# Two short waited memsets behind each third gather of the fourth attention layer of a graph network

### What is the reference?

```python
z = jnp.einsum('nd,hdf->nhf', h, W)
a_src, a_dst = (att[:, :F], att[:, F:])
es = jnp.einsum('nhf,hf->nh', z, a_src)
ed = jnp.einsum('nhf,hf->nh', z, a_dst)
e = jax.nn.leaky_relu(es[src] + ed[dst], SLOPE)
e = jnp.where(e == 0.0, NEG, e)
m = jax.ops.segment_max(e, dst, num_segments=N)
ex = jnp.exp(e - m[dst])
denom = jax.ops.segment_sum(ex, dst, num_segments=N)
alpha = ex / safe                       # safe: denom[dst], or 1 where it is 0
out = jax.ops.segment_sum(alpha[:, :, None] * z[src], dst, num_segments=N)
```

### What does the change do?

The last argument of `gather_rows` in the fourth layer's loop goes from its default of 0 to 3.

```diff
                     elif n >= 8:
                         e.wait_ge(*att.onehot.at(n // 4 - 1))
-                    gather_rows(e, Gt[:, n // 2 % GB], ZTAB, n, v_in.sem(n // 2))
+                    gather_rows(e, Gt[:, n // 2 % GB], ZTAB, n, v_in.sem(n // 2), 3)
```

### What did one profiled run look like?

One profiled execution on the slowest core, in us unless ns is written; L12 is line 12 of the kernel. 1 busy time (PEld: TensorE's weight loads), 2 busy tenths in 40 slices (PEclk: granted clock), 3 DMA queues, 4 the chain that ended last, 5 costly groups with the idle time before them and its releaser, 6 DMA issues.

```text
span 4772.1 us, 74946 instructions
## 1 busy us (share of the span) xinstructions
PE 3715.6 (78%) x19152; PEld 2466.2 (52%) x19152; DVE 3210.1 (67%) x8314; ACT 2670.3 (56%) x8902; POOL 2713.6 (57%) x3273
## 2 busy tenths in 40 slices
PE   6878999836499999969566767678999956666665
PEld 2346666635244444559345555555555545455454
DVE  9975777453489999875778888743333446666754
ACT  6855777523288888745246777732333335565522
POOL 5777777777788888317167777530000047777244
PEclk9988999859599999989789998888999977777778
DMA  3023333525233333333456666510000024434344
GB/s 134 22 57 92 92 91 91 86 64 142 77 92 91 91 91 92 42 99 92 139 163 176 178 179 177 138 51 1 14 7 14 12 83 104 104 102 103 37 132 149
DMA packets 278826, 441.41 MB, mean 92 GB/s; under 512 B 114083, under 2 KB 192782, under 8 KB 278158
## 3 DMA queue, kind: packets, MB, share of 16 engines
q0 software_dynamic: 124624, 331.70, 27.6%
q1 hardware_dynamic: 147230, 98.37, 7.3%
q10 hardware_dynamic: 6560, 6.55, 0.4%
HBM read 368.84 MB, written 67.60 MB: 91 GB/s over the span
## 4 chain that ended last, share of the span: by engine, by line
PE 41%; POOL 18%; DVE 17%; issue 14%; DMA 5%; ACT 4%; DVEq 1%; SPq 0%; POOLq 0%; ACTq 0%
PE PB L2032 7%; PE PB L3192 7%; POOL bigt L1028 7%; POOL bigt L2684 5%; PE PB L3176 4%; PE PB L2042 2%; PE PB L1584 2%; PE PB L732 2%; PE PB L2566 2%; DVE bigt L711 2%; PE PB L1572 1%; ACT XNT L2650 1%; PE PB L2054 1%; DVE XNT L2967 1%; PE PB L2049 1%
## 5 line engine op out<-in xcount | busy, mean ns | idle before, releaser
L2566 PE MATMUL PB<-XNT 128*128 128x260 f32 x1760 | 572.6, 462 | 29.5 <-DVE bigt L2538 26.2
L2004 POOL DMA_INDIRECT bigt<-YTAB,bigt x440 | 493.9, 1122 | 125.0 <-issue 122.6
L2684 POOL DMA_INDIRECT bigt<-ZTAB,DO x440 | 448.4, 1019 | 136.4 <-issue 120.1
L1028 POOL DMA_INDIRECT bigt<-HTAB,bigt x440 | 426.1, 968 | 153.0 <-issue 89.7
L365 POOL DMA_INDIRECT RECS<-bigt x391 | 386.3, 988 | 167.6 <-issue 78.0
L723 ACT ACTIVATE bigt<-bigt 128x128 f16<-128x128 f16 x1214 | 373.9, 388 | 143.2 <-DVE bigt L696 143.2
L2650 ACT ACTIVATE XNT<-bigt 128x65 f32<-128x65 f32 x1768 | 446.3, 336 | 0.0
L2032 PE MATMUL PB<-bigt 128*128 128x512 f32 x880 | 399.5, 595 | 3.0 <-DVE bigt L2224 3.0
L2566 PEld LDWEIGHTS PB<-XNT 128*128 128x128 f32 x1760 | 356.5, 224 | 87.7 <-DVE XNT L2446 31.2
L2102 ACT ACTIVATE bigt<-bigt 128x64 f32<-128x64 f32 x1320 | 327.6, 334 | 83.1 <-DVE bigt L2205 83.1
L732 PE MATMUL PB<-bigt 128*128 128x440 f16 x1564 | 351.1, 353 | 28.1 <-ACT bigt L723 20.4
(11 more groups left out here) (491 smaller groups left out, 9553.0 us busy)
## 6 DMA issues: line engine op xcount, KB each, us to landing
bigt<-YTAB,bigt POOLq DMA_INDIRECT x552
bigt<-SRT SPq DMA_DIRECT2D x56, 128.0 KB
OUTS<-bigt SPq DMA_DIRECT2D x56, 128.0 KB, 2.4
SRT<-bigt SPq DMA_DIRECT2D x11, 640.0 KB, 9.5
bigt<-HTAB,bigt POOLq DMA_INDIRECT x440
bigt<-ZTAB,DO POOLq DMA_INDIRECT x440, 2.8
KVTAB<-bigt SPq DMA_DIRECT2D x25, 258.0 KB
YTAB<-bigt SPq DMA_DIRECT2D x10, 640.0 KB, 9.9
```

The lines of the kernel that those rows point to most:

```text
L1028: e.indirect_dma_start(out=Gt[:, g % GB, j, :], out_offset=None, in_=HTAB, in_offset=bass.IndirectOffsetOnAxis(ap=SO[:, g * G + j:g * G + ...
L2004: e.indirect_dma_start(out=Gt[:, g % GB, j, :], out_offset=None, in_=YTAB, in_offset=bass.IndirectOffsetOnAxis(ap=SO[:, g * G + j:g * G + ...
L2566: m = e.matmul(self.PV[n % len(self.PV)], self.OH[:, g % self.MB, j, :], self.msg[:, g % self.MB, j, :], start=(k == 0), stop=(k == self.H ...
L2684: e.indirect_dma_start(out=dst[:, j, :], out_offset=None, in_=table, in_offset=bass.IndirectOffsetOnAxis(ap=DO[:, g * G + j:g * G + j + 1] ...
```

### How fast was the old version?

| | us |
|---|---|
| median of 3 runs | 4768.95 |
| range of the runs | 4761.59 to 5261.7 |
| the profiled execution | 4773.86 |
| its span | 4772.1 |

### What did the forecast say?

The prediction took GpSimd's issuing of gathers to bound the fourth layer's attention. Rests adding 77 us, less 17 us for shorter gathers and a few for earlier last rows, gave 4769 + 57 = 4826 us, range 4788 to 4850 us.

### What happened to the run time?

Run time went up by 1.7%.

The changed kernel takes 4848.6 us (median of 8 runs, 4843.81 to 4849.74) against 4763.65 us before, so 85 us slower; the ratio is 1.0174, 95% interval 1.0162 to 1.0185, and leaves out one slow run of the kernel before (5261.7 us). The time lies in the predicted range, 1.4 us under its upper end. TensorE, VectorE and ScalarE have as many instructions as before; only GpSimd has more, 292 memsets.

The account below looks back on a forecast made before the run.

Parts of the forecast that it names:

- GpSimd bounds the loop, the others have room: Fourth layer's attention: GpSimd's issuing of 440 gathers sets the time; TensorE, VectorE and ScalarE can absorb what is added there.
- A rest costs 0.53 us, 146 of them 77 us: Fourth layer's loop: each added memset pair costs 0.45 + 0.38 - 0.30 = 0.53 us of GpSimd's time, 77 us in all.
- The gathers become shorter and give about 17 us back, and the last rows a few more: Fourth layer's gathers: 1019 towards 968 ns if rests are the cause, 17 of 22 us counted; last rows landing sooner, a few.
- The rival: Fourth layer's loop: rests shorten long gathers and VectorE's landings, giving back over 77 us, about 4750 us; no separate chance given.

### Why was the prediction right in direction and range, and short by 28 us of the difference?

The forecast was 4826 us, 57 us over a time before of 4769 us. Measured were 85 us more, 4763.65 to 4848.6 us. That this stayed under the upper end of the range, 4850 us, is in part luck: the time before came out 5 us under the 4769 us that had been used, and 85 us on top of that would have been 4854 us.

**The cause.** GpSimd's issuing of gathers sets the pace of the fourth attention layer's loop, and whatever GpSimd is given there is paid in full. The 146 rests (each two one-row memsets, both waited for) take 81 us of its time (57.0 us of memsets, 8.5 us between the two of a pair, 15.5 us more ahead of the gathers), the gathers became 5.2 us longer, and the kernel 85 us slower. This is shown by runs. The table sets GpSimd's time in the loop (gathers, the idle time ahead of them, memsets and the idle time ahead of those) beside the measured time, both as differences from the kernel before (584.8 us in the loop):

| what was changed in the fourth layer's loop | gathers | idle ahead | memsets with their idle | loop, difference | time, difference |
|---|---|---|---|---|---|
| two waited memsets behind each third gather | 453.6 | 151.9 | 65.5 | +86.2 | +85.0 |
| the same, waits put off to the next rest | 455.9 | 114.7 | 70.7 | +56.5 | +54.1 |
| one waited memset | 463.8 | 132.7 | 28.5 | +40.2 | +37.3 |
| one-hot blocks made twice, no rests | 462.6 | 135.8 | 0 | +13.6 | +15.5 |
| 147 pairs of the memsets on VectorE, none on GpSimd | 440.9 | 135.8 | 0 | -8.1 | -7.7 |
| 46 one-hot blocks shortened, no rests | 423.2 | 135.8 | 0 | -25.8 | -22.1 |
| 46 one-hot blocks shortened, two waited memsets | 432.6 | 152.0 | 65.2 | +65.0 | +66.0 |

All seven agree within 4 us, whether GpSimd's time was changed by its own instructions or by VectorE's. The sum is GpSimd's whole time from its first gather to its last, so the agreement says that the kernel's time changed in this loop and nowhere else. That it is GpSimd's own work which fills the loop is said by its idle time: in the kernel before, 120.1 of the 136.4 us are the bare 0.30 us from one gather to the next.

**GpSimd bounds the loop, the others have room.** Right. It was read from the waits: VectorE waited 136.2 us for rows between 3900 and 4400 us while GpSimd never waited over 0.3 us at a time for a buffer. With 61 us of waited memsets on VectorE the kernel took 4756.88 us, 8 us less than before, and VectorE's wait for rows in that stretch fell to 60.4 us.

**A rest costs 0.53 us, 146 of them 77 us.** Nearly right: 81.0 us, 0.555 us each. The rows of the first layer's loop, which has such rests, gave all three parts: the memsets, the gap between them and the gap behind them.

**The gathers become shorter and give about 17 us back, and the last rows a few more.** This is the step that failed. The prediction took the 968 ns of the first layer's gathers, against 1019 ns in the fourth, for an effect of the rests, with an "if". With the rests the fourth layer's gathers took 1031 ns: 5 us were added where 17 and a few had been subtracted. With the 4 us by which the rests cost more, that makes up the missing 28 us, within 2 us.

The long gathers come from VectorE. A gather that began while a wide VectorE instruction with both inputs from SBUF was running, with over 0.18 us of it left, ended 0.82 to 0.85 us after that instruction, in all 54 cases in the trace of before and all 72 in that of the changed kernel, where a gather otherwise takes 0.95 us. The longest of these (1.22 us) makes a block of the one-hot matrix by which TensorE sums the rows: a gather that began 0.24 us behind its start took 1.80 us. A gather that had begun first was not lengthened by such an instruction, nor was one that began beside an instruction with one input from PSUM. With 46 of the 55 one-hot blocks shortened to 8 of 1024 columns and no rests, the gathers took 962 ns on the mean, less than those with rests in the first layer. The rests take no VectorE instruction away, and with them 72 gathers began inside a wide one in place of 54. In the first layer's loop only 20 gathers took over 1.00 us, against 56 in the fourth.

The Trainium skill, page "SBUF — State Buffer", section "Who interferes with whom", says that a VectorE instruction with two inputs in SBUF contends with a GpSimd instruction that reads SBUF. A gather takes its row numbers from a tile in SBUF, and the traces agree: 1.80 us for a gather that began in the one-hot instruction, 0.94 us for one that began 0.18 us ahead of it. The same section infers that a `tensor_tensor` leaves descriptor generation alone. For gathers that had begun the traces bear that out (97 in the kernel before, none over 0.99 us). For gathers that began behind it the measurement decides, and they were held up.

**How much the VectorE instructions cost** is not a fixed price for each. It depends on how much of one is left when a gather begins. Making all 55 one-hot blocks twice cost 14 us in gathers, a half of what had been expected for it, and with one memset instead of two the gathers grew by 15 us with the same VectorE program. Worked out for each gather from the VectorE instruction in which it began (its remainder plus 0.82 us, where it had begun at least 0.03 us before and the sum is over 0.95 us), the gathers' time over 0.95 us comes to 31 us in the kernel before, 35 us with the rests, 47 us with one memset and 24 us with the memsets on VectorE; measured were 31, 36, 46 and 23 us. So a change of GpSimd's rhythm or of VectorE's moves the beginnings, and that accounts for 5 us in one kernel and 15 us in another. Why the beginnings fall where they do was not worked out.

**The rival,** that the rests shorten both gathers and landings and give all 77 us back, did not come about. From issue to landing a gather took 2.8 us on the median with rests as without, and VectorE's wait for landing rows rose from 136.2 to 191.7 us between 3900 and 4400 us.

### What carries over to other kernels?

Where one engine issues without a pause and the others wait for what it brings, anything added to it is paid in full, and a time for each extra instruction can be read from a place in the same trace that already has it; add the gap that a wait leaves behind it (here 0.27 or 0.51 us), as the waits were worth 30 of the 85 us. Do not take a difference in mean duration between two loops for the effect of the one feature in which you happen to compare them: look first at what the other engines run beside the long instances. What counts is the instruction that the other engine is running as the instance begins, not all that overlaps it. A pause on the pacing engine was no cure for instances that another engine lengthens; shortening that engine's instruction was.

### What did the runs show of the hardware?

- A gather of 128 rows takes GpSimd 0.95 us and 0.30 us pass to the next. If it begins while a wide VectorE instruction (0.43 to 1.22 us) with two inputs from SBUF is running, it ends 0.82 us after that instruction and takes up to 2.0 us. This held in the traces of all eight kernels, for 488 of the 490 gathers that began over 0.04 us behind such an instruction's start and with over 0.18 us of it left. The other two began in the first of two in a row, ended 0.82 us after the second and took 2.8 and 2.9 us; why these two, and not others that met such a pair, stays open.
- If such a VectorE instruction begins while the gather is under way, the gather is not lengthened (97 cases in the kernel before, at most 0.99 us). Nor did VectorE instructions with one input from PSUM lengthen a gather (21 cases in the changed kernel, 0.95 us).
- A one-row memset takes GpSimd 0.195 us. Waited for, it is followed by 0.27 us ahead of a gather, by 0.27 and 0.51 us in turn when two such memsets stand in the rest, and by 0.16 us when the wait is put off. The cause of the two lengths stays open.
- 294 waited memsets on VectorE, 61 us with their idle time, made the kernel 8 us faster: moved in time, VectorE's wide instructions held the gathers up by 23 us in place of 31.
